# Fused attention and frequency layer: later weight requests, first keys and queries a tile sooner, and a new order of scores and value blocks at the end of the head

## The chip, the cores and the metric

One Trainium2 chip, all 8 cores. Each core computes one of the 8 batch entries, with the same program and no traffic between cores. The metric is the device time of the slowest core in microseconds (us).

## The reference

For every batch entry `x` (4096 tokens of 1024 numbers, float32):

```python
xn = _layernorm(x, axis=-1)
x = x + attn(xn, Wq, bq, Wk, bk, Wv, bv, Wo, bo) + ffn(xn, w_freq_real, w_freq_imag, bias)
```

`attn` is 16-head attention with 64 numbers a head: queries, keys and values by three 1024x1024 products, softmax of the scaled scores, the values weighted with it, and an output product. `ffn` takes a Fourier transform of each token, multiplies it with a complex 1024x1024 matrix, transforms back, keeps the real part and adds a bias. Since all of that is linear, the kernel builds one real 1024x1024 matrix on the chip and multiplies with it.

## The kernel before, in words

The program has one instruction stream for each engine (TensorE is `te`, ScalarE `sc`, VectorE `v`, SyncE `sp`, GpSimd `gp`), ordered by semaphores. The tokens stand in 32 tiles of 128. Work is cut into 64 groups (8 pairs of heads by 8 blocks of 512 queries) of 16 steps. A step makes scores for two blocks of 128 keys (`scores(u)`, lines 599 and 601), ScalarE takes their exponentials (`exps(u)`, line 749), and TensorE multiplies them with the values (`values(u)`, lines 614 and 616). The sums of the exponentials are added by VectorE (`add`, lines 904 and 908) or on TensorE (`sums`, line 636). Between these, TensorE works on "filler" jobs: keys `K`, queries `Q`, values `V`, and the pieces of the matrix of the second branch.

The **head** is the first 16 steps (about 122 us). It normalises and transposes x and makes the keys, queries and values that the first group needs. For tile t:

- SyncE requests the tile (line 984). There are 7 tile buffers, so tile t is requested once tile t-7 is normalised.
- VectorE takes its statistics in `stats(t)` (lines 781, 782, 786). ScalarE makes the reciprocal deviation for two tiles at once in `rstd(t)` (lines 715 and 721); `rstd(t)` waits for the statistics of tile t+1.
- VectorE normalises even tiles (`normed`, line 915), ScalarE odd ones (line 729).
- TensorE transposes the tile (`transposes(t)`, line 502), and ScalarE copies the result to `xnt` (line 761). ScalarE's row is: `normed(t+1)` if t is even, the copy of tile t, `exps(t-6)`, then `rstd(t+2)` if t is even. So the copy of tile 3 stands behind `rstd(4)`, which wants the statistics of tile 5.
- From t = 4 on TensorE also does the jobs `plan.head[t - 4]`: `K0` and `Q0` (the first keys and queries, 8 matmuls each, both out of tiles 0 to 3) at t = 4, one block of values `V` of 16 matmuls at t = 5 and 6, and so on by fours, and from t = 5 on `scores(t - 5)`.
- VectorE moves each `Q` and `V` out of PSUM in `consume(j)` (lines 797 and 802), ScalarE the keys (line 737).

VectorE's row in its loop is: for odd t `normed(t+1)` and a small helper; then from t = 5 on `consume` of the jobs `plan.head[t - 5]`; then `stats(t+3)`; then for even t from 8 on one `add`.

GpSimd issues the weight loads, which convert float32 to float16 on the way (lines 1042, 1048, 1057 and 1059, the bias rows of the output 1067 and 1068). Its first nine requests (keys, queries and values of the first pair, a bias row for the values in two parts, two bias rows `bz`, keys and queries of the second pair) go out one after the other with no wait but that for a memset. The tenth waits for the last keys of the head. Then come the loads of the frequency weights (`load_wf`, lines 1036 and 1037); the first waits for the last value block `V(0,15)`. VectorE's first two sums of these weights (`chore`, lines 835 and 839) stand in its row ahead of `copy_po(0)` (line 896), for which `values` of the second group waits.

At the end of the head TensorE does the last keys `k7`, then the last two value blocks `va` and `vb` between `scores(28)` to `scores(31)`. `values(24)` to `values(27)` stand among them. A plan with estimated costs sets the order from step 16 on; the change does not touch it.

Of the kernel before, what the change touches and what calls it, by code (L numbers as in the profile page):

```python
# [301 lines left out]
def build_nc():  # L302
    plan = Plan()
    jobs = plan.jobs
# [127 lines left out]
    with contextlib.ExitStack() as stack:  # L432
        def sem(name):
            return stack.enter_context(nc.semaphore(name))

        s_con = sem("consts_in")
        s_tw = sem("twiddles_in")
        s_x = [sem(f"x_in{i}") for i in range(NXT)]
# [14 lines left out]
        s_tp = sem("transposed")  # L453
        s_xt = sem("xnt")
        s_dft = sem("dft_sums")
        s_id = sem("identity_in")
        s_bz = sem("bias_rows_in")
# [37 lines left out]
        def _(te):  # L495
            def transposes(t):
                wait_normed(te, t)
                if t >= 1:
                    te.wait_ge(s_xt, t)
                for j in range(8):  # L500
                    at = 512 * (j % 2) + j // 2
                    last = te.transpose(ptr[:, j * 128:(j + 1) * 128],
                                        XN[t % 2][:, at:at + 509:4], ID)
                last.then_inc(s_tp, 1)
# [8 lines left out]
            def filler(j, i, halves=False):  # L513
                kind = jobs[j]
                b = pf[plan.bank[j]]
                if i == 0 and plan.before[j] is not None:
                    wait_consumed(te, plan.before[j])
                end = i == plan.n_slots(kind) - 1
                if kind[0] == "K":
                    p, tb = kind[1:]  # L520
                    if i == 0 and tb == 0:
                        te.wait_ge(s_wk[p % 2], (p // 2 + 1) * 16)
                    w = WKB[:, (p % 2) * 1024 + i * 128:(p % 2) * 1024 + (i + 1) * 128]
                    mm = product(b, w, XNT[:, i * T + tb * 512:i * T + (tb + 1) * 512],
                                 i == 0, end, halves)
                elif kind[0] == "Q":
                    p, tb = divmod(kind[1], 8)
                    if i == 0 and tb == 0:
                        te.wait_ge(s_wq[p % 2], (p // 2 + 1) * 16)
                    w = WQB[:, (p % 2) * 1024 + i * 128:(p % 2) * 1024 + (i + 1) * 128]  # L530
                    mm = product(b, w, XNT[:, i * T + tb * 512:i * T + (tb + 1) * 512],
                                 i == 0, end, halves)
                elif kind[0] == "V":
                    v, tt = kind[1:]
                    if i == 0 and tt == 0:
                        te.wait_ge(s_wv, (v + 1) * 48)
                    t, k = 2 * tt + i // 8, i % 8
                    mm = product(b[:, (i // 8) * 256:(i // 8 + 1) * 256],
                                 XNT[:, k * T + t * 128:k * T + (t + 1) * 128],
                                 WVB[:, k * 256:(k + 1) * 256], k == 0, k == 7, halves)  # L540
                elif kind[0] == "F":
                    t, h = divmod(kind[1], 2)
                    if i == 0 and kind[1] == 0:
                        te.wait_ge(s_con2, plan.con_ord[plan.where[("D2", 3, 1, 1)]] + 1)
                    if i < 8:
                        mm = product(b, XNT[:, i * T + t * 128:i * T + (t + 1) * 128],
                                     MM[:, i * 1024 + h * 512:i * 1024 + (h + 1) * 512],
                                     i == 0, False, halves)
                    else:
                        mm = product(b, EB, BZ[:, h * 512:(h + 1) * 512], False, True, halves)  # L550
                elif kind[0] == "D1":
                    r, a = kind[1:]
                    m, cc = divmod(i, 2)
                    if i == 0:
                        te.wait_ge(s_tw, 16)
                        te.wait_ge(s_dft, plan.chore_ord[("U", r % 2, a, 5 if r % 2 else 3)] + 1)
                    u = ub(r // 2, a)
                    mm = product(b, u[:, (2 * m + cc) * 128:(2 * m + cc + 1) * 128],
                                 tw(r, cc)[:, m * 256:m * 256 + 512], i == 0, end, halves)
                elif kind[0] == "D2":  # L560
                    r, nb, pp = kind[1:]
                    h, i2 = divmod(i, 4)
                    m, cc = divmod(i2, 2)
                    if i == 0:
                        te.wait_ge(s_dft, plan.chore_ord[("W", r, 9)] + 1)
                    v = vq(r // 2, 2 * pp + h)
                    col = cc * 512 + m * 256 + nb * 128
                    mm = product(b[:, h * 256:(h + 1) * 256], v[:, col:col + 128],
                                 tw(2 * pp + h, cc)[:, m * 256:(m + 1) * 256],
                                 i2 == 0, i2 == 3, halves)  # L570
                else:
                    t, h = divmod(kind[1], 2)
                    first = 6 if kind[0] == "O2" else 0
                    if i == 0:
                        te.wait_ge(s_wo, 16)
                        te.wait_ge(s_nrm, 3 * 48 if kind[0] == "O1" else 3 * (57 + t // 4))
                    c = first + i
                    mm = product(b, ot(c)[:, t * 128:(t + 1) * 128],
                                 XNT[:, c * T + h * 512:c * T + (h + 1) * 512],
                                 i == 0, end, halves)  # L580
                if end:
                    mm.then_inc(s_fil, 1)
# [73 lines left out]

            te.wait_ge(s_id, 16)
            for t in range(NTT):
                transposes(t)
                if t == 4:  # L660
                    te.wait_ge(s_con, 3 * 16)
                    te.wait_ge(s_bz, 2 * 16)
                if t >= 8 and t % 2 == 0:
                    values(t - 8)
                    values(t - 7)
                if t >= 4:
                    if t % 4 == 0:
                        te.wait_ge(s_xt, t)
                    for j in plan.head[t - 4]:
                        for i in range(plan.n_slots(jobs[j])):  # L670
                            filler(j, i)
                if t >= 5:
                    scores(t - 5)
            te.wait_ge(s_xt, NTT)
            k7, va, vb = (plan.head[NTT - 4 + i][0] for i in range(3))
            for i in range(8):
# [2 lines left out]
            values(24)  # L679
            values(25)  # L680
            scores(28)
            for i in range(16):
                filler(va, i)
            scores(29)
            values(26)
            values(27)
            scores(30)
            for i in range(16):
                filler(vb, i)
            scores(31)  # L690
            for s in range(NST, NSTEP):
                step(s)
            now, at = plan.open_at_end
# [79 lines left out]
        def _(v):  # L773
# [144 lines left out]
            def neg_mean_rstd(t):  # L918
                c = t % 8
                v.wait_ge(s_rs, t + 1)  # L920
                if t >= 8:
                    wait_normed(v, t - 8)
                v.scalar_tensor_tensor(NMR[:, c:c + 1], MV[:, 2 * c:2 * c + 1], -1.0,
                                       RSTD[:, c:c + 1], ALU.mult, ALU.mult).then_inc(s_nm, 1)
# [6 lines left out]
            for t in range(NTT + 5):  # L931
                if t % 2 and t + 1 < NTT:
                    normed(t + 1)
                    neg_mean_rstd(t + 2)
                if t == 5:
                    v.wait_ge(s_con, 3 * 16)
                    v.wait_ge(s_wv, 48)
                if 5 <= t:
                    for j in plan.head[t - 5]:
                        if j not in plan.key_ord:  # L940
                            consume(j)
                if t + 3 < NTT:
                    stats(t + 3)
                if t >= 8 and t % 2 == 0:
                    add((t - 8) // 2)
# [74 lines left out]
        def _(gp):  # L1020
# [24 lines left out]
            def load_wq(p):  # L1045
                if p >= 2:
                    gp.wait_ge(s_fil, fil(("Q", 8 * (p - 2) + 7)))
                gp.dma_start(out=WQB[:, (p % 2) * 1024:(p % 2 + 1) * 1024],
                             in_=wq_d[:, p, :]).then_inc(s_wq[p % 2], 16)
# [12 lines left out]

            load_wk(0)
            load_wq(0)
            load_wv(0)
            gp.wait_ge(s_ms, 1)
            gp.dma_start(out=BZ[0:1, :], in_=bo_d).then_inc(s_bz, 16)
            gp.dma_start(out=BZ[1:2, :], in_=fb_d).then_inc(s_bz, 16)
# [76 lines left out]
```

## Time and profile before

| | us |
|---|---|
| median of 3 runs | 2237.23 |
| lowest and highest | 2030.93 and 2254.7 |
| the profiled execution | 2030.67 |
| span of its slowest core (core 0), from the first to the last instruction | 2029.0 |
| spans of cores 0 to 7 | 2029.0, 2022.6, 2026.2, 2021.2, 2026.3, 2027.8, 2022.4, 2028.7 |
| ScalarE busy | 1946.5 (96%) |
| TensorE busy | 1908.8 (94%) |
| VectorE busy | 1602.4 (79%) |
| mean granted TensorE clock, core 0 | 0.996 |

The trace counts from the first instruction of the program on a core. In its rows PE is TensorE's matmuls, DVE VectorE, ACT ScalarE, POOL GpSimd, SP SyncE; `q` behind a name is the engine's sequencer. A queue q0 holds the DMAs that GpSimd issues, q1 those of SyncE. All views are of core 0 where nothing else is said.

### The profile page before, as it was taken

Reading aid. Unit: us, or ns where it says so; the run is one execution under the profiler, and the core shown is the slowest. Engines: PE = TensorE matmul, PEld = TensorE weight load, DVE = VectorE, ACT = ScalarE, POOL = GpSimd, SP = SyncE. Lnnn points to the kernel's source line nnn. Section 1 sums busy time; section 2 is a strip of 40 time slices with the busy share of each in tenths; the row PEclk is TensorE's granted clock in tenths of the full one; section 3 lists DMA queues with packets and bytes.
Section 4 is the critical chain, followed back from the end, with each engine's and each line's share of the span. In section 5 each row is a group of like instructions: output and inputs, shape, how many; then the busy total and the mean of one; then the engine's idle time right before and its main releaser. Section 6 shows DMA issues by size and latency. Waiting matters only on the chain.

```text
span 2029.0 us, 48542 instructions; the slowest of 8 cores (2021.2 to 2029.0 us)
## 1 busy us (share of the span) xinstructions
PE 1908.8 (94%) x15504; PEld 764.8 (38%) x15504; DVE 1602.4 (79%) x1845; ACT 1946.5 (96%) x2137; POOL 34.0 (2%) x67
## 2 busy tenths in 40 slices
PE   4989989999999999999999999999988999999997
PEld 2533333334444333444333333334433333333322
DVE  5956777587678888888888888888878888888787
ACT  4979899999999999999999999999999999999997
POOL 1001000000000000000000000000000000000000
PEclk9999999999999999999999999999999999999999
DMA  8543021100002121001121211210001333323674
GB/s 214 155 79 53 1 43 32 35 17 2 2 2 59 50 64 56 19 2 46 53 59 58 63 49 47 74 53 2 7 1 32 85 95 105 105 84 111 209 220 143
DMA packets 65997, 131.15 MB, mean 65 GB/s; under 512 B 7776, under 2 KB 8800, under 8 KB 65632
## 3 DMA queue, kind: packets, MB, share of 16 engines
q1 hardware_dynamic: 55440, 110.65, 17.2%
q0 software_dynamic: 9744, 17.31, 5.7%
q8 instruction: 142, 2.33, 0.5%
q14 instruction: 95, 0.78, 0.1%
q10 hardware_dynamic: 576, 0.09, 0.0%
HBM read 99.19 MB, written 46.14 MB: 72 GB/s over the span
## 4 chain that ended last, share of the span: by engine, by line
PE 67%; ACT 13%; issue 12%; DVE 6%; DMA 2%; ACTq 0%; DVEq 0%; POOL 0%; SPq 0%; POOLq 0%
PE pF L509 23%; PE pS L599 21%; PE pO L614 17%; ACT pbuf L749 13%; PE pF L636 3%; DVE psum_p L908 2%; DMA slots<-x 1%; PE pF L510 1%; DVE st L781 1%; DVE st L782 1%; DVE slots L813 1%; PE pS L601 1%; PE pS L508 0%; DMA wvb<-wi 0%; PE pO L616 0%
## 5 line engine op out<-in xcount | busy, mean ns | idle before, releaser
L749 ACT ACTIVATE pbuf<-pS 128x1024 f16<-128x1024 f32 x2048 | 1888.1, 1214 | 37.3 <-PE pS L601 26.9
L908 DVE TENSOR_TENSOR psum_p<-psum_p,pbuf 128x2048 f16<-128x2048 f16 x804 | 981.7, 1221 | 56.2 <-ACT pbuf L749 16.2
L599 PE MATMUL pS<-qbuf,kbuf 64*128 64x512 f16 x1888 | 620.0, 381 | 46.0 <-ACT pbuf L749 36.0
L614 PE MATMUL pO<-pbuf,slots 128*64 128x512 f16 x2048 | 622.9, 385 | 6.1 <-DVE po_copy L896 5.4
L601 PE MATMUL pS<-qbuf,kbuf 64*128 64x512 f16 x1888 | 628.0, 385 | 0.0
L616 PE MATMUL pO<-pbuf,slots 128*64 128x512 f16 x2048 | 624.0, 386 | 0.0
L599 PEld LDWEIGHTS pS<-qbuf,kbuf 64*128 64x128 f16 x1888 | 150.2, 93 | 522.1 <-issue 515.3
L614 PEld LDWEIGHTS pO<-pbuf,slots 128*64 128x64 f16 x2048 | 186.2, 109 | 254.5 <-issue 165.7
L616 PEld LDWEIGHTS pO<-pbuf,slots 128*64 128x64 f16 x2048 | 186.4, 109 | 0.0
L818 DVE TENSOR_TENSOR xh<-pF,xh 128x512 f32<-128x512 f32 x124 | 85.7, 691 | 89.1 <-PE pF L510 88.7
L601 PEld LDWEIGHTS pS<-qbuf,kbuf 64*128 64x128 f16 x1888 | 155.2, 93 | 0.0
L510 PE MATMUL pF<-slots,xnt 128*64 128x512 f16 x512 | 144.9, 385 | 0.0
L509 PE MATMUL pF<-slots,xnt 128*64 128x512 f16 x512 | 144.9, 385 | 0.0
L509 PE MATMUL pF<-xnt,slots 128*64 128x512 f16 x496 | 137.4, 382 | 6.6 <-DVE xnt L818 3.0
L510 PE MATMUL pF<-xnt,slots 128*64 128x512 f16 x496 | 138.6, 385 | 0.0
L509 PE MATMUL pF<-xnt,wqb 128*64 128x512 f16 x496 | 131.6, 385 | 2.1 <-DVE kbuf L793 1.2
L510 PE MATMUL pF<-xnt,wqb 128*64 128x512 f16 x496 | 131.7, 385 | 0.0
L509 PE MATMUL pF<-xnt,wkb 128*64 128x512 f16 x448 | 123.4, 384 | 2.0 <-DVE qbuf L797 1.4
L510 PE MATMUL pF<-xnt,wkb 128*64 128x512 f16 x448 | 123.6, 384 | 0.0
L509 PE MATMUL pF<-wvb,xnt 128*64 128x256 f16 x768 | 104.8, 275 | 0.0
L510 PE MATMUL pF<-wvb,xnt 128*64 128x256 f16 x768 | 104.8, 275 | 0.0
L896 DVE COPY po_copy<-pO 128x512 f32<-128x512 f32 x63 | 43.1, 685 | 77.4 <-PE pO L616 77.4
(100 smaller groups left out, 1879.7 us busy)
## 6 DMA issues: line engine op xcount, KB each, us to landing
part_scr<-xh SPq DMA_DIRECT2D x112, 256.0 KB, 2.1
slots<-x SPq DMA_DIRECT2D x32, 512.0 KB, 4.6
xh<-x SPq DMA_DIRECT2D x64, 256.0 KB, 3.1
xh<-part_scr SPq DMA_DIRECT2D x60, 256.0 KB, 2.8
xnt<-part_scr SPq DMA_DIRECT2D x52, 256.0 KB, 4.8
out<-xnt SPq DMA_DIRECT2D x52, 256.0 KB, 2.9
out<-xh SPq DMA_DIRECT2D x12, 256.0 KB, 2.8
wkb<-wk POOLq DMA_DIRECT2D x8, 256.0 KB, 7.3
```

Source lines behind the costliest of these rows:

```text
L509: te.matmul(b[0:64, :], w[:, 0:64], x, start=start, stop=stop, skip_group_check=True)
L510: return te.matmul(b[64:128, :], w[:, 64:128], x, start=start, stop=stop, tile_position=(0, 64), skip_group_check=True)
L599: te.matmul(b[:, 0:512], k[0:64, kc * 128:(kc + 1) * 128], q[0:64, :], start=True, stop=True)
L601: te.matmul(b[:, 512:1024], k[64:128, kc * 128:(kc + 1) * 128], q[64:128, :], start=True, stop=True, tile_position=(64, 0)).then_inc(s_sc, 1)
L614: te.matmul(b[0:64, :], v[:, 0:64], e[:, 0:512], start=(kc == 0), stop=(kc == 31), skip_group_check=True)
L616: mm = te.matmul(b[64:128, :], v[:, 64:128], e[:, 512:1024], start=(kc == 0), stop=(kc == 31), tile_position=(0, 64), skip_group_check=True)
L636: te.matmul(b[0:64, :], ONE, e[:, 0:512], start=start and n == 0, stop=stop and n == 1, skip_group_check=True)
L749: sc.activation(pbuf(s)[:, (u % 2) * 1024:(u % 2 + 1) * 1024], ps[sbuf_of(u)], AF.Exp, bias=-LN64, scale=0.125).then_inc(s_ex, 1)
L781: v.bn_stats(o[:, 0:6], x[:, 0:512]).then_inc(s_st, 1)
L818: op = v.tensor_tensor(row_buf(n), b, row_buf(n), ALU.add)
L896: v.tensor_copy(POS, po).then_inc(s_poc, 1)
L908: v.tensor_tensor(psb(g), psb(g), pbuf(s), ALU.add).then_inc(s_add, 1)
```

## The change: what it does

1. GpSimd waits for x tile 1 ahead of its third request (the weights for the values), and for 16 transposed tiles ahead of the two `bz` rows, which stand before keys and queries of the second pair. These four requests thus go out in the middle of the head.
2. TensorE does `K0` and `Q0` before the transposes of tile 4, as soon as tile 3 is copied. Its waits for the constants and the `bz` rows go to where they are first used.
3. VectorE moves `Q0` out at t = 4, before `stats(7)`, and no longer at t = 5, behind `normed(6)`.
4. At the end of the head `scores(29)` goes ahead of `va`, `scores(30)` in the middle of it, and `scores(31)` ahead of `vb`.

```diff
@@ TensorE, the loop of the head @@
             for t in range(NTT):
+                if t == 4:
+                    te.wait_ge(s_xt, t)
+                    for j in plan.head[0]:
+                        for i in range(plan.n_slots(jobs[j])):
+                            filler(j, i)
                 transposes(t)
-                if t == 4:
-                    te.wait_ge(s_con, 3 * 16)
-                    te.wait_ge(s_bz, 2 * 16)
...
-                if t >= 4:
+                if t >= 5:
...
@@ TensorE, the end of the head @@
+            te.wait_ge(s_con, 3 * 16)
             te.wait_ge(s_xt, NTT)
...
             scores(28)
-            for i in range(16):
+            scores(29)
+            for i in range(8):
                 filler(va, i)
-            scores(29)
+            scores(30)
+            for i in range(8, 16):
+                filler(va, i)
             values(26)
             values(27)
-            scores(30)
+            scores(31)
             for i in range(16):
                 filler(vb, i)
-            scores(31)
@@ VectorE @@
+                if t == 4:
+                    v.wait_ge(s_con, 3 * 16)
+                    consume(plan.where[("Q", 0)])
                 if t == 5:
-                    v.wait_ge(s_con, 3 * 16)
                     v.wait_ge(s_wv, 48)
-                if 5 <= t:
+                if 6 <= t:
                     for j in plan.head[t - 5]:
@@ GpSimd @@
             load_wq(0)
+            gp.wait_ge(s_x[1], 16)
             load_wv(0)
+            gp.wait_ge(s_tp, 16)
             gp.wait_ge(s_ms, 1)
```

A filler job of kind `F` waits for the constants and the `bz` rows before the first of its kind; this comes hundreds of us later.

TensorE's row from its start, before. The 40 matmuls on `identt` are the transposes of tiles 0 to 4, `wkb` is `K0`, `wqb` is `Q0`, `wvb` the first value block:

```order
L502 MATMUL pS<-identt,slots 128x128 x40
L508 MATMUL pF<-xnt,wkb 128x512 x8
L508 MATMUL pS<-xnt,wqb 128x512 x8
L502 MATMUL pS<-identt,slots 128x128 x8
L508 MATMUL pF<-wvb,xnt 128x256 x16
```

and now:

```order
L502 MATMUL pS<-identt,slots 128x128 x32
L508 MATMUL pF<-xnt,wkb 128x512 x8
L508 MATMUL pS<-xnt,wqb 128x512 x8
L502 MATMUL pS<-identt,slots 128x128 x16
L508 MATMUL pF<-wvb,xnt 128x256 x16
```

The transposes of tile 4 now stand behind `K0` and `Q0`; nothing else has moved there.

VectorE's row at the same place, before, from the statistics of tile 6 (the first three rows) to those of tile 8:

```order
L781 BN_STATS st<-slots 128x6
L782 BN_STATS st<-slots 128x6
L786 BN_AGGR mv<-st 128x2
L781 BN_STATS st<-slots 128x6
L782 BN_STATS st<-slots 128x6
L786 BN_AGGR mv<-st 128x2
L915 TENSOR_SCALAR slots<-slots,mv,rstd 128x1024
L923 SCALAR_TENSOR_TENSOR nmr<-mv,rstd 128x1
L797 TENSOR_SCALAR qbuf<-pS,bqkt 128x512
L781 BN_STATS st<-slots 128x6
```

and now (its lines are numbered 7 higher):

```order
L788 BN_STATS st<-slots 128x6
L789 BN_STATS st<-slots 128x6
L793 BN_AGGR mv<-st 128x2
L804 TENSOR_SCALAR qbuf<-pS,bqkt 128x512
L788 BN_STATS st<-slots 128x6
L789 BN_STATS st<-slots 128x6
L793 BN_AGGR mv<-st 128x2
L922 TENSOR_SCALAR slots<-slots,mv,rstd 128x1024
L930 SCALAR_TENSOR_TENSOR nmr<-mv,rstd 128x1
L788 BN_STATS st<-slots 128x6
```

The move of the queries out of PSUM has gone ahead of the statistics of tile 7 and of the normalising of tile 6.

TensorE's row at the end of the head, before, from `scores(28)` (the first two rows) on; `wvb` rows are `va` and `vb`:

```order
L599 MATMUL pS<-qbuf,kbuf 128x512
L601 MATMUL pS<-qbuf,kbuf 128x512
L508 MATMUL pF<-wvb,xnt 128x256 x16
L599 MATMUL pS<-qbuf,kbuf 128x512
L601 MATMUL pS<-qbuf,kbuf 128x512
L614 MATMUL pO<-pbuf,slots 64x512
L616 MATMUL pO<-pbuf,slots 64x512
L614 MATMUL pO<-pbuf,slots 64x512
L616 MATMUL pO<-pbuf,slots 64x512
L599 MATMUL pS<-qbuf,kbuf 128x512
L601 MATMUL pS<-qbuf,kbuf 128x512
L508 MATMUL pS<-wvb,xnt 128x256 x16
```

and now, from `scores(29)` on (lines numbered 2 higher):

```order
L601 MATMUL pS<-qbuf,kbuf 128x512
L603 MATMUL pS<-qbuf,kbuf 128x512
L508 MATMUL pF<-wvb,xnt 128x256 x8
L601 MATMUL pS<-qbuf,kbuf 128x512
L603 MATMUL pS<-qbuf,kbuf 128x512
L508 MATMUL pF<-wvb,xnt 128x256 x8
...
L601 MATMUL pS<-qbuf,kbuf 128x512
L603 MATMUL pS<-qbuf,kbuf 128x512
L508 MATMUL pS<-wvb,xnt 128x256 x16
```

Before, two pairs of score matmuls stood ahead of the last value block behind `scores(28)`; now there are three.

## Rows read from the trace of the kernel before

**Rows 1.** Chain that ended last, 0 to 140 us: start, duration, what.

```profile
13.73 24.04 DMA slots<-x
```

**Rows 2.** Chain that ended last, 100 to 135 us.

```profile
122.58 0.43 POOL wvb L1036
...
123.10 8.07 DMA wvb<-wi
...
132.67 0.69 DVE po_copy L896
...
133.50 0.60 PE pO L614
```

**Rows 3.** Busy time by stretch: length, PE, PEld, DVE, ACT, POOL, clock, DMA share, GB/s.

```profile
38.00:102.00 64.00, 57.86 (x492) 35.87 (x489) 57.63 (x108) 59.86 (x82) 0.00 (x0) 1.00 0.53 162
```

**Rows 4.** Waits, 38 to 102 us: who for whom, us in total, times, longest.

```profile
DVE st L781 <- DMA slots<-x: 0.6, 1, 0.6
```

**Rows 5.** Timeline, 26 to 45 us: start, duration, instruction, idle before it.

```profile
27.38 0.69 DVE L781 BATCH_NORM_STATS2 st<-slots 128x6 f32<-128x512 f32 x1 [1.66 <-DMA slots<-x]
...
29.57 1.01 ACT L761 ACTIVATE xnt<-pS 128x1024 f16<-128x1024 f16 x1
...
30.90 1.01 PE L502 MATMUL pS<-identt,slots 128*128 128x128 f16 x8 [4.16 <-DVE slots L915]
...
31.71 2.96 PE L508 MATMUL pF<-xnt,wkb 128*128 128x512 f16 x8
...
33.20 0.69 DVE L781 BATCH_NORM_STATS2 st<-slots 128x6 f32<-128x512 f32 x1 [0.97 <-DMA slots<-x]
...
34.51 1.89 PE L508 MATMUL pS<-xnt,wqb 128*128 128x512 f16 x8
...
35.66 0.81 DVE L915 TENSOR_SCALAR slots<-slots,mv,rstd 128x1024 f16<-128x1024 f32 x1 [0.86 <-ACT rstd L721]
...
36.51 0.75 DVE L797 TENSOR_SCALAR qbuf<-pS,bqkt 128x512 f16<-128x512 f32 x1
...
37.87 0.69 DVE L781 BATCH_NORM_STATS2 st<-slots 128x6 f32<-128x512 f32 x1 [0.61 <-DMA slots<-x]
...
42.66 0.81 DVE L915 TENSOR_SCALAR slots<-slots,mv,rstd 128x1024 f16<-128x1024 f32 x1 [0.97 <-ACT rstd L721]
```

**Rows 6.** DMA queues, 5 to 25 us: packets, MB, share of 16 engines.

```profile
q0 software_dynamic: 728, 1.20, 52.1%
```

**Rows 7.** The same, 25 to 30 us.

```profile
q1 hardware_dynamic: 237, 0.86, 53.2%
q0 software_dynamic: 244, 0.34, 49.6%
```

**Rows 8.** DMA issues, 0 to 5 us: KB, median us from issue to landing.

```profile
wvb<-wv POOLq DMA_DIRECT2D x1, 512.0 KB, 18.4
...
wqb<-wq POOLq DMA_DIRECT2D x1, 256.0 KB, 14.8
```

**Rows 9.** Timeline, 0 to 10 us, GpSimd's requests and the statistics of tile 1.

```profile
2.24 0.54 POOL L1048 DMA_DIRECT2D wqb<-wq  x1
...
2.76 0.55 POOL L1057 DMA_DIRECT2D wvb<-wv  x1
...
5.30 0.61 POOL L1042 DMA_DIRECT2D wkb<-wk  x1
...
7.77 0.69 DVE L781 BATCH_NORM_STATS2 st<-slots 128x6 f32<-128x512 f32 x1 [0.48 <-DMA slots<-x]
```

**Rows 10.** Timeline, 105 to 134 us.

```profile
116.39 1.93 ACT L749 ACTIVATE pbuf<-pS 128x1024 f16<-128x1024 f32 x2
116.74 0.37 PE L599 MATMUL pS<-qbuf,kbuf 64*128 64x512 f16 x1 [0.16 <-issue]
...
122.15 0.69 DVE L802 TENSOR_TENSOR slots<-pS,bvb 128x512 f16<-128x512 f32 x1 [2.36 <-PE pS L508]
...
131.27 0.95 DVE L835 TENSOR_TENSOR xh<-wvb 128x512 f16<-128x512 f16 x2 [8.43 <-DMA wvb<-wi]
```

**Rows 11.** The same places on core 3.

```profile
40.95 0.81 DVE L915 TENSOR_SCALAR slots<-slots,mv,rstd 128x1024 f16<-128x1024 f32 x1 [1.29 <-PE pS L502]
...
120.42 0.69 DVE L802 TENSOR_TENSOR slots<-pS,bvb 128x512 f16<-128x512 f32 x1 [2.36 <-PE pS L508]
```

**Rows 12.** The first frequency sums on core 1.

```profile
126.66 0.95 DVE L835 TENSOR_TENSOR xh<-wvb 128x512 f16<-128x512 f16 x2 [5.18 <-DMA wvb<-wi]
```

More of the change, by code:

```diff
@@ L543, in filler @@
                     if i == 0 and kind[1] == 0:
+                        te.wait_ge(s_con, 3 * 16)
+                        te.wait_ge(s_bz, 2 * 16)
                         te.wait_ge(s_con2, plan.con_ord[plan.where[("D2", 3, 1, 1)]] + 1)
@@ L673, in _ @@
                     scores(t - 5)
+            te.wait_ge(s_con, 3 * 16)
             te.wait_ge(s_xt, NTT)
```

## The prediction

> **What bounds the kernel now.** I read the page first: over the whole span ScalarE is busy 96% and TensorE 94%, so the steps after the head leave nothing for this change, which touches only the first 122 us. What it can do is let the part behind the head start sooner or later. So I read the head: the chain of waits, then the timeline where the chain turns, then the DMA queues, then other cores at the same places.
>
> The chain shows three stretches. From 13.73 us it is one transfer, x tile 8, which lands just before 37.87 [rows 1, 5]. From 38 to 102 us VectorE, ScalarE and TensorE form a ring; VectorE is busy 57.63 of 64 us [rows 3], and it waits for a tile once, for 0.6 us [rows 4]. At the end the chain is the last value block, then GpSimd's first request for frequency weights at 122.58, whose second half takes 8.07 us, then the first sums of these weights, then the copy of `pO` at 132.67, and TensorE goes on at 133.50 [rows 2].
>
> Does a shift of the head reach the end? Core 3 normalises tile 8 at 40.95 and core 0 at 42.66, 1.71 us apart; the last value block leaves PSUM at 120.42 and 122.15, 1.73 us apart [rows 5, 10, 11]. So a shift at 42 us is kept through the ring. Core 3 also has the shortest span, 2021.2 against 2029.0. I carry the shift to the end in full.
>
> **The later requests.** The values' weights are asked for at 2.76 us now; with the wait for tile 1, whose statistics start at 7.77 [rows 9], at about 7.8. That is 5 us later. But the queue of GpSimd still holds the keys' and queries' weights then: the latter were requested at 2.24 and took 14.8 us to land, to 17.0 [rows 8, 9]. The values' weights, requested at 2.76 with 18.4 us, end at 21.2, just behind. The two queues share the engines packet by packet (244 packets against 237 in 25 to 30 us [rows 7]), so what is in the queue behind the queries' weights does not slow x before 17 us, and a request at 7.8 is there in time to follow without a gap. I take zero for tiles 2 to 5. Bounds: if the requests come 5 us late into a queue that has run dry, or need long to start, tile 5 gains at most the time of all packets of the values' weights and their bias. The q0 queue took 52.1% of 20 us, 10.4 us, for 1.20 MB [rows 6]; 0.50 MB of values' weights and 0.13 MB of bias rows are 0.63/1.20 of this, 5.5 us. On the other side, a late landing of these weights costs nothing until it passes 38 us, where the first value block is made; landed at 21.2, plus 5, leaves 12 us.
>
> The keys and queries of the second pair and the `bz` rows leave the first 40 us. That lets tiles 7 and 8 land earlier by up to their share, about 4 us (0.5 MB at the same price per MB). It is worth something only if VectorE is ready for them, which the next part denies. In the middle of the head they meet a queue with room: DMA share 0.53 [rows 3], and only one wait for a tile of 0.6 us [rows 4]. Cost zero. Their first use is behind step 16.
>
> The Trainium skill (SBUF — State Buffer, "SBUF: two separate sides") says that GpSimd can't write the descriptors of its DMAs while VectorE runs an operation that uses both ports. Here the request at 5.30 beside VectorE's statistics took 0.61 us against 0.54 to 0.55 with VectorE idle [rows 9], so the trace shows no such stop. By the rule the values' weights could start later than I say, which would move the result toward the first rival below.
>
> **K0 and Q0 sooner on TensorE.** Both need tile 3 in `xnt`. Its copy starts at 29.57, since it stands behind the `rstd` that wants the statistics of tile 5, which landed at 27.38, and ends at 30.58 [rows 5]. Before, transposes of tile 4 came first (30.90), K0 at 31.71 and Q0 ended at 34.51 + 1.89 = 36.40. Now K0 starts at about 30.65. From K0's start to Q0's end were 4.69 us. K0's eight matmuls took 2.96 us and Q0's eight 1.89, so TensorE was slow at first; without the 8 transposes ahead of it two more matmuls fall into the slow stretch, and each costs about 0.21 more: 5.1 us. Q0 ends at 35.75 (bound below 35.35, with 4.69 again). TensorE thus gains 0.65 us.
>
> **Q0's move on VectorE.** This is the step I expect to cost. Before, VectorE used the time in which TensorE made K0 and Q0: statistics of tile 7 at 33.20, tile 6 normalised at 35.66, then Q0 out at 36.51, tile 8's statistics at 37.87. Now Q0's move stands ahead of tile 7's statistics, and VectorE waits for it from about 32.2 to 35.85 with tile 7 at hand. Behind this wait stand the statistics of tile 7, hence `rstd(6)` on ScalarE, hence tile 6 and 7, hence everything. Added up with the distances of rows 5: Q0's move at 35.75 + 0.11 = 35.86; it takes 0.66 until the next can start: tile 7's statistics at 36.52; from there to normalising tile 6 were 35.66 - 33.20 = 2.46: 38.98; from there to the next statistics 36.51 - 35.66 = 0.85, since Q0 no longer stands there: tile 8's statistics at 39.83; from there to normalising tile 8 were 42.66 - 37.87 = 4.79: 44.62. Before it was 42.66. The front of the head thus ends 1.96 us later. Tile 8 would have been there at 37.87 or earlier, so its earlier landing is of no use. Bounds with x as before: +1.6 (Q0 ends at 35.35) and +2.4 (the 0.4 us the other way).
> The transposes of tile 4 also come behind Q0, at about 35.8, and tile 4's copy at 36.5. This is hidden: value block 0 needs it, and can be done by 40.1, before VectorE asks for it at 41.4. If that cover were gone, each us late there would be a us.
>
> **The end of the head.** ScalarE takes exponentials 27 and 28 in 116.39 to 118.32 [rows 10]. `scores(29)` may start only when 27 is done, at about 117.4, and TensorE is free at 117.06 after `scores(28)` (0.32): it waits 0.4 us, where before it went on with `va`. Then also one more pair of score matmuls, 0.32 us, stands ahead of `vb`. So `vb` ends 0.7 us later, and with it the request for the frequency weights at 122.58 that the chain hangs on. What is won is that exponentials 29 to 31 run about 1 us sooner; but ScalarE has to stop behind them anyway until the copy of `pO` [rows 2], so I count nothing. Bounds: 0 if the wait and the pair hide, +1.1.
>
> **The sum.** 2.0 + 0.7 = 2.7 us on core 0: span 2029.0 + 2.7 = 2031.7. The profiled execution took 2030.67, 1.67 more than its span: 2033.4 us. This is 9% below the median of the three runs, 2237.23, because the profiled execution lies there too; it agrees with the lowest of them, 2030.93. The forecast is for a run like these two.
>
> **Rivals.**
> First, x does arrive sooner: the q0 queue runs dry before the values' weights are asked for, and tile 5 lands up to 5.5 us earlier. For it: q0 and q1 take turns and q0's packets took half the engines' time [rows 6, 7]. Against it: q0 held 17 us of work. Then all of the front moves by that: 2.0 - 5.5 + 0.7 = -2.8 us, 2027.9 us, a gain, though one within 2%. It decides from 2.7 us of earlier landing of tile 5.
> Second, slower still: the first load of frequency weights is drawn out. VectorE waited 8.43 us for it on core 0 and 5.18 on core 1, which asked earlier [rows 10, 12]. All eight cores ask for the same rows; when cores are brought closer together (the early ones lose most from Q0's wait), more of them load at once. Priced at that difference once more, 3.25 us: 2036.6 us. It counts from the first us by which that wait grows beyond 8.43. The opposite, core 0 with the 5.18 of core 1, gives 2030.1.
> Third, the wait at Q0 is there but is made good in the ring, since VectorE has 6.4 idle us in 64: then only the 0.7 stays, 2031.4. Against it stand the 1.71 and 1.73 us of cores 0 and 3.
>
> **How the numbers follow.** The forecast has 0.5, the first rival 0.2, the second 0.2, the third 0.1. The range goes from below the first rival's full price to above the second's, with about a us for scatter between runs: 2026.5 to 2039. About 2% (41 us) can be told from no change in a measurement of this kernel; no case comes near it, and 41 us is a third of the head. Faster by more than 2%: 0.01; within: 0.97; slower: 0.02.
>
> **What would show it.** In the changed kernel's profile: VectorE idle some 3.5 us ahead of Q0's move (L804), which starts at about 35.9; tile 8's statistics at 39.8 without a wait for a DMA; tile 8 normalised at 44.6; tile 5's statistics at 27.4 as before; GpSimd's four late requests near 70 us with no wait of VectorE for x; `vb` ended at about 124.7; the copy of `pO` near 135.4. I am wrong if tile 5's statistics start before 26 us, if tile 8 is normalised before 43 us, or if the wait for the first frequency weights differs from 8.4 us by more than 2.

## The result, and the profile after

| | before | after |
|---|---|---|
| median of 16 runs each, us | 2030.99 (2029.19 to 2254.7) | 2036.05 (2033.22 to 2259.36) |
| profiled execution, us | 2030.67 | 2035.74 |
| its slowest core, span | core 0, 2029.0 | core 6, 2034.1 |

The ratio of after to before is 1.0021, with a 95% interval of 1.0012 to 1.003: 4.3 us slower (2.4 to 6.1). That is within the 2%, as forecast, and 1.6 us more than the 2.7 us of the forecast. Some executions of every kernel are some per cent longer, with a lower granted clock on one die, and the ratios here and below leave them out; some others are only about 10 us longer, with two cores at a granted clock of 0.98, and stay in.

The forecast was added up for core 0, the slowest core before. That core is not the slowest now: its span is 2026.7, 2.3 less than before, though its front is longer, since tile 5 landed 1.3 us sooner on it (26.06 instead of 27.38) and its wait for the first frequency weights was 5.20 us instead of 8.43. Which core is slowest changes with such scatter, so below I compare slowest cores for the mechanism and means of all cores for the sizes.

I read the front of the head first. The timeline of core 6, its slowest core, with the same columns as [rows 5]:

```profile
27.05 0.69 DVE L788 BATCH_NORM_STATS2 st<-slots 128x6 f32<-128x512 f32 x1 [2.12 <-DMA slots<-x]
...
30.50 3.57 PE L508 MATMUL pF<-xnt,wkb 128*128 128x512 f16 x8 [4.69 <-ACT xnt L768]
...
33.87 2.31 PE L508 MATMUL pS<-xnt,wqb 128*128 128x512 f16 x8
...
36.02 0.61 PE L502 MATMUL pS<-identt,slots 128*128 128x128 f16 x8
36.29 0.75 DVE L804 TENSOR_SCALAR qbuf<-pS,bqkt 128x512 f16<-128x512 f32 x1 [4.39 <-PE pS L508]
36.72 1.02 ACT L768 ACTIVATE xnt<-pS 128x1024 f16<-128x1024 f16 x1 [4.94 <-PE pS L502]
36.96 0.68 DVE L788 BATCH_NORM_STATS2 st<-slots 128x6 f32<-128x512 f32 x1
...
38.64 0.29 ACT L722 ACTIVATE lnv<-mv,epsb 128x2 f32<-128x2 f32 x1 [0.89 <-DVE mv L793]
39.02 0.20 ACT L728 ACTIVATE rstd<-lnv 128x2 f32<-128x2 f32 x1
39.17 0.69 ACT L744 ACTIVATE kbuf<-pF,bqkt 128x512 f16<-128x512 f32 x1
...
40.10 1.91 PE L508 MATMUL pF<-wvb,xnt 128*128 128x256 f16 x16 [1.60 <-ACT kbuf L744]
...
40.20 0.69 DVE L788 BATCH_NORM_STATS2 st<-slots 128x6 f32<-128x512 f32 x1
...
45.70 0.81 DVE L922 TENSOR_SCALAR slots<-slots,mv,rstd 128x1024 f16<-128x1024 f32 x1 [1.31 <-PE pS L502]
```

Cores differ by some us in when x lands, so I count from the start of tile 5's statistics (27.05 here, 27.38 in [rows 5]). Q0's move stands 9.24 us behind it and waited 4.39 us; tile 8's statistics stand 13.15 behind it (10.49 before), and tile 8 normalised 18.65 (15.28 before). The first value block (40.10) waited for the move of K0 (L744), which stands on ScalarE behind `rstd(6)` (38.64 and 39.02). `rstd(6)` itself waited 0.89 us for VectorE's statistics of tile 7, with the copy of tile 4 (36.72) done.

On two cores there is more. The windows of core 0 and core 3 of the changed kernel, the same stretch; the number behind POOL is TensorE's granted clock:

```profile
core 0: us, PE busy (x) PEld busy (x) DVE busy (x) ACT busy (x) POOL busy (x), PEclk, DMA share, GB/s
36.00:40.00 4.00, 1.82 (x20) 1.60 (x21) 3.04 (x7) 3.01 (x6) 0.00 (x0) 1.00 0.01 1
40.00:42.00 2.00, 2.00 (x23) 1.47 (x21) 1.57 (x4) 0.89 (x2) 0.00 (x0) 1.00 0.71 258
```
```profile
core 3: us, PE busy (x) PEld busy (x) DVE busy (x) ACT busy (x) POOL busy (x), PEclk, DMA share, GB/s
36.00:40.00 4.00, 2.21 (x19) 1.80 (x20) 2.86 (x7) 3.02 (x6) 0.00 (x0) 0.89 0.08 20
40.00:42.00 2.00, 2.00 (x12) 0.92 (x10) 0.72 (x2) 0.19 (x1) 0.00 (x0) 0.50 1.03 242
```

On core 3 the granted clock is at 0.50 of full speed, 1.2 GHz, from 40 to 42 us, in the middle of the first value block, which thus takes 2.93 us instead of 1.91:

```profile
38.40 2.93 PE L508 MATMUL pF<-wvb,xnt 128*128 128x256 f16 x16 [1.60 <-ACT kbuf L744]
```

Core 5 does the same. From tile 8's statistics to tile 8 normalised there are 7.06 and 7.05 us on these two cores and 5.5 on each of the other six.

The chain of waits at the end of the head, core 6 of after, to hold against [rows 2]:

```profile
126.52 0.43 POOL wvb L1045
126.94 0.09 issue
127.03 8.44 DMA wvb<-wi
135.57 0.44 DVE xh L842
...
136.97 0.69 DVE po_copy L903
```

The timeline there, against [rows 10]; TensorE waits for an exponential ahead of `scores(29)`, as forecast:

```profile
119.76 0.37 PE L601 MATMUL pS<-qbuf,kbuf 64*128 64x512 f16 x1 [0.16 <-issue]
...
120.57 0.37 PE L601 MATMUL pS<-qbuf,kbuf 64*128 64x512 f16 x1 [0.42 <-ACT pbuf L756]
...
126.08 0.69 DVE L809 TENSOR_TENSOR slots<-pS,bvb 128x512 f16<-128x512 f32 x1 [2.04 <-PE pS L508]
```

From `scores(28)` to the last value block's move there are 6.32 us, 5.41 before. Everything behind it is later by as much.

The later requests, GpSimd's timeline and the DMA issues of core 6:

```profile
2.24 0.54 POOL L1057 DMA_DIRECT2D wqb<-wq  x1
7.79 0.53 POOL L1066 DMA_DIRECT2D wvb<-wv  x1 [5.01 <-DMA slots<-x]
```
```profile
wvb<-wv POOLq DMA_DIRECT2D x1, 512.0 KB, 13.4
```
```profile
69.63 0.71 POOL L1078 DMA_DIRECT2D bz<-bo_row  x1 [60.25 <-PE pS L502]
```

The values' weights are asked for at 7.79 and land 13.4 us later, at 21.2. In [rows 8, 9] they were asked for at 2.76 and landed at 2.76 + 18.4 = 21.2. The request came 5 us later and the data at the same time.

With the rows of all eight cores of the two profiled executions, as means in us. Among the cores of one kernel the start of tile 5's statistics varies by about 2 us, the distance from there to tile 8's statistics by 1.5, and the last one, to the copy of `pO`, by nearly 4 (7.0 to 10.9), so a mean tells more than one core:

| | before | after | difference |
|---|---|---|---|
| tile 5's statistics start | 26.96 | 26.23 | -0.73 |
| from there to tile 8's statistics | 10.20 | 13.03 | +2.83 |
| from there to tile 8 normalised | 5.07 | 5.89 | +0.82 |
| from there to `scores(28)` | 74.10 | 74.13 | +0.03 |
| from there to the last value block's move | 5.40 | 6.32 | +0.92 |
| from there to the copy of `pO` | 8.72 | 9.14 | +0.42 |
| the copy of `pO` starts | 130.44 | 134.74 | +4.30 |
| span | 2025.52 | 2029.55 | +4.03 |

The 4.3 us by which the copy of `pO` is later are the 4.0 of the spans and the 4.3 of the times. The front of the head gives 3.65 us of it, less 0.73 by which tile 5 landed sooner; the end of the head gives 0.92, and the distance to the copy of `pO` 0.42.

### The profile page after: what moved, and what is told of

Read it like the earlier page. It is cut to its first block, busy times and chain, and to the rows that moved or that the text cites. A ratio compares the mean times of both kernels' runs of the same rounds, so it can differ in the third digit from the quotient of the medians.

```text
span 2034.1 us, 48545 instructions; the slowest of 8 cores (2025.5 to 2034.1 us)
## 1 busy us (share of the span) xinstructions
PE 1910.0 (94%) x15504; PEld 764.6 (38%) x15504; DVE 1603.0 (79%) x1845; ACT 1946.4 (96%) x2137; POOL 34.2 (2%) x67
## 3 DMA queue, kind: packets, MB, share of 16 engines
q1 hardware_dynamic: 55440, 110.65, 17.4%
## 4 chain that ended last, share of the span: by engine, by line
PE 67%; ACT 13%; issue 12%; DVE 6%; DMA 2%; ACTq 0%; DVEq 0%; SPq 0%; POOL 0%; POOLq 0%
PE pF L509 23%; PE pS L601 21%; PE pO L616 17%; ACT pbuf L756 13%; PE pF L638 3%; DVE psum_p L915 2%; DMA slots<-x 1%; PE pF L510 1%; DVE slots L820 1%; DVE st L788 1%; PE pF L508 1%; PE pS L603 1%; DVE st L789 1%; PE pS L508 0%; DMA wvb<-wi 0%
```

## The experiments

All times are against the kernel before, run beside it on the same chip. "Distance" is the mean over the eight cores from tile 5's statistics to tile 8 normalised. Four kernels whose front is that of before have 15.27, 15.48, 15.54 and 15.56 (15.46 on the mean), and late_end, a fifth, 15.62, so a difference of 0.3 us in it means nothing.

**The later requests alone** (req_only): part 1 of the change, with the waits of TensorE moved to where they are used.

```diff
             load_wq(0)
+            gp.wait_ge(s_x[1], 16)
             load_wv(0)
+            gp.wait_ge(s_tp, 16)
```

> The kernel before with only the requests moved (values' weights behind tile 1, bz rows and second pair's weights behind 16 transposes). My theory: tile 5's statistics start within 1 us of before on the same core (25.8 to 28.1), tiles 7 and 8 land about 30 instead of 33 to 38, TensorE and VectorE still make Q0 beside tile 7's statistics, so tile 8 is normalised 15.3 us behind the start of tile 5's statistics or up to 1 us less: time -1 to 0 us against before. Rival (the requests themselves cost, by their packets in the middle of the head): VectorE waits for x between 66 and 84 us, time +1 us or more.

Distance 15.54, the copy of `pO` at 130.51 (130.44 before), tile 5's statistics at 25.91 on the mean. Median 2034.94 us, ratio 1.0024 (1.0008 to 1.0041). Six of its twelve times lie between 2028.4 and 2029.9 and five near 2040, and in the profiled execution, one of those five, cores 6 and 7 have a granted clock of 0.983 and 0.982 and spans of 2037.7 and 2039.2, while the other six have 2024.7 on the mean (2025.5 for the eight of before). So the time can't decide here. The head shows nothing that the requests cost or give.

**The end alone** (end_only): part 4 of the change.

```diff
             scores(28)
+            scores(29)
...
-            scores(29)
             values(26)
             values(27)
-            scores(30)
+            scores(31)
             for i in range(16):
                 filler(vb, i)
-            scores(31)
```

> The kernel before with only the new order of scores and value blocks at the end of the head. My theory: from scores(28) to the move of the last value block out of PSUM 6.3 us instead of 5.4, request for the frequency weights and copy of pO 0.9 us later, time +0.9 us (0 to +1.5). Rival (earlier exponentials 29 to 31 pay): time below before, -0.5 us or less.

Median 2031.81, ratio 1.0016 (0.9992 to 1.004): the time alone tells nothing. From `scores(28)` to the last value block's move it is 6.32 us on each core against 5.40 on each core of before: +0.92, on the upper side of the 0.7 of the forecast.

**The front alone** (front_only): parts 2 and 3.

> The kernel before with only K0 and Q0 ahead of the transposes of tile 4 and Q0's move ahead of tile 7's statistics; all requests as before, end as before. My theory: tile 8 is normalised 18.2 to 18.7 us behind the start of tile 5's statistics, against 15.3 before; time +3 us (+2 to +3.5), most of the changed kernel's +4.3. Rival (the loss needs the moved requests or the end): less than +1 us.

Median 2033.03, ratio 1.0012 (1.0001 to 1.0023), +2.4 us. Distance 18.90, above the range expected; one core of eight (core 6, 19.55) has the lowered clock. The front makes the kernel slower by itself. The time is too coarse to say whether by more than the 2.0 us of the forecast (its interval is 0.2 to 4.7 us); the distance says +3.4.

**VectorE's move alone** (dve_only): part 3 without part 2, so Q0's move goes ahead of tile 7's statistics, and TensorE makes K0 and Q0 where it did before.

```diff
+                if t == 4:
+                    v.wait_ge(s_con, 3 * 16)
+                    consume(plan.where[("Q", 0)])
                 if t == 5:
-                    v.wait_ge(s_con, 3 * 16)
                     v.wait_ge(s_wv, 48)
-                if 5 <= t:
+                if 6 <= t:
```

> The kernel before with only Q0's move on VectorE ahead of tile 7's statistics; TensorE's row as before. Read from the profile by the distance from the start of tile 5's statistics to the normalising of tile 8 (mean of 8 cores: before 15.3, both edits of the front 18.9). My theory: VectorE's wait for Q0 holds tile 7's statistics and all behind them, 17.9 to 18.7 us. Rival (the loss comes only from the transposes of tile 4 behind Q0 on TensorE): 15.3 to 15.8.

Distance 20.10, more than both parts together (18.90); one execution, 2035.31 us. Q0's move stands 9.78 us behind tile 5's statistics on the mean, 9.28 in front_only, and from tile 8's statistics to tile 8 normalised there are 6.41 against 5.70. Its slowest core, core 1:

```profile
39.36 0.69 ACT L737 ACTIVATE kbuf<-pF,bqkt 128x512 f16<-128x512 f32 x1
...
40.30 2.54 PE L508 MATMUL pF<-wvb,xnt 128*128 128x256 f16 x16 [3.49 <-ACT kbuf L737]
...
47.16 0.81 DVE L915 TENSOR_SCALAR slots<-slots,mv,rstd 128x1024 f16<-128x1024 f32 x1 [1.94 <-ACT rstd L721]
```

The same core from 42 to 43 us, with the columns of the windows above:

```profile
42.00:43.00 1.00, 1.00 (x6) 0.41 (x4) 0.10 (x2) 0.09 (x1) 0.00 (x0) 0.50 0.89 262
```

TensorE stands still for 3.49 us for K0's move, and the clock is at 0.50 afterwards. Five of the eight cores show the low clock. The expectation was too low since it had neither K0's move nor the clock in it.

**TensorE's order alone** (pe_only): part 2 without part 3. VectorE takes tile 7's statistics first, as before.

```diff
             for t in range(NTT):
+                if t == 4:
+                    te.wait_ge(s_xt, t)
+                    for j in plan.head[0]:
+                        for i in range(plan.n_slots(jobs[j])):
+                            filler(j, i)
                 transposes(t)
```

> The kernel before with only K0 and Q0 ahead of the transposes of tile 4 on TensorE; VectorE's row as before. Same distance. Theory A (a second path I left out: the copy of tile 4 waits for those transposes, and the reciprocal deviation of tiles 6 and 7 stands behind it on ScalarE): 17.5 to 18.4 us. Theory B (only VectorE's order costs, as the prediction has it): 14.6 to 15.5, since Q0 is made sooner.

Distance 17.74, where the prediction would have the 15.3 of before or less; 2032.78 us in one execution. Core 5, its slowest:

```profile
36.41 0.61 PE L502 MATMUL pS<-identt,slots 128*128 128x128 f16 x8
...
37.12 1.02 ACT L766 ACTIVATE xnt<-pS 128x1024 f16<-128x1024 f16 x1 [5.20 <-PE pS L502]
38.04 0.29 ACT L720 ACTIVATE lnv<-mv,epsb 128x2 f32<-128x2 f32 x1
...
38.80 0.81 DVE L920 TENSOR_SCALAR slots<-slots,mv,rstd 128x1024 f16<-128x1024 f32 x1 [4.53 <-ACT rstd L726]
```

ScalarE stands for 5.20 us at the copy of tile 4, whose transposes now come behind K0 and Q0. `rstd(6)`, ready in terms of statistics since 34.3, stands behind that copy in ScalarE's row, and VectorE waits 4.53 us for it before it normalises tile 6. So moving tile 4's transposes is enough to delay the front by 2.3 us (17.74 against 15.46, the mean of the four), though VectorE's row is that of before.

**K0's move sooner** (k0_soon): parts 2 and 3, and ScalarE moves K0 at t = 4, behind `normed(5)` and ahead of the copy of tile 4, no longer at t = 5, behind `rstd(6)`.

```diff
-                if t >= 5 and t % 4 == 1:
+                if t >= 9 and t % 4 == 1:
                     first_keys(t // 4 - 1)
                 if t % 2 == 0 and t < NTT:
                     normed(t + 1)
+                if t == 4:
+                    first_keys(0)
```

> Both edits of the front (requests and end as before), and K0's move on ScalarE brought from behind the reciprocal deviation of tiles 6 and 7 to ahead of tile 4's copy. Same distance. Theory (the first value block waits for K0's move, since both use one bank of PSUM, and this costs the last 0.7 us that the prediction missed): 18.0 to 18.4 us, and the first value block starts right behind the transposes of tile 5. Rival (the 0.7 us come from ScalarE's exponentials): 18.8 to 19.1.

Distance 17.72 against 18.90 and 18.92. To tile 8's statistics there are 12.94 us, as before that edit (13.20 and 13.03), and from there to tile 8 normalised 4.79 on each core, where after has 5.50 on six cores and 7.05 on two. That is also less than the 5.11 that seven of the eight cores of before have. The distance is below the range expected: beside the 0.7 us, front_only has 0.2 on the mean from its core with the lowered clock, and 0.26 more up to tile 8's statistics. Core 6:

```profile
34.12 0.69 ACT L742 ACTIVATE kbuf<-pF,bqkt 128x512 f16<-128x512 f32 x1 [2.03 <-PE pF L508]
...
37.46 0.61 PE L502 MATMUL pS<-identt,slots 128*128 128x128 f16 x8 [1.26 <-ACT xnt L768]
37.91 1.91 PE L508 MATMUL pF<-wvb,xnt 128*128 128x256 f16 x16
```

TensorE goes from tile 5's transposes to the first value block without a pause, and no core has the lowered clock there. Cores 0 and 6 have it later, from 46 to 50 us (a mean granted clock of 0.57 on core 0), and need 75.0 us from tile 8 normalised to `scores(28)` where the other six need 74.2. One execution took 2033.69 us.

**The frequency chores later** (late_chores): the kernel before, but the planner gives VectorE no sums of frequency weights before step 20.

```diff
         def chore_ready(c, s):
+            if s < 20:
+                return False
```

> The kernel before with the sums of the frequency weights planned from step 20 on instead of step 16 (one line in the plan), nothing else. My theory (the first frequency load is on the path, since its sums stand in VectorE's row ahead of the copy of pO): VectorE's copy of pO starts near 125 instead of 127 to 133 us, TensorE has no idle stretch of 5 us there, time -4 to -6 us. Rival (the stall only moves to the next thing that waits, or is given back in the ring later): -1 to 0 us.

Median 2024.22, ratio 0.9974 (0.9963 to 0.9984): 5.3 us faster (3.2 to 7.5). The copy of `pO` starts at 124.6 to 127.7, on the mean at 126.30 instead of 130.44. Core 4, its slowest, VectorE's row:

```profile
122.75 0.69 DVE L804 TENSOR_TENSOR slots<-pS,bvb 128x512 f16<-128x512 f32 x1 [2.36 <-PE pS L510]
127.67 0.69 DVE L898 COPY po_copy<-pO 128x512 f32<-128x512 f32 x1 [4.23 <-PE pO L618]
```

The copy now waits for its own operand. It stands 4.92 us behind the last value block's move on every core, so in before the wait for the frequency weights cost what goes beyond that, 3.8 us on the mean.

**Both: later chores and the new end** (late_end).

> The kernel before, with the late chores of late_chores and with the new order at the end of the head; nothing else. Theory (the new end order costs 0.9 us wherever the path runs through vb and the copy of pO, and late_chores has not moved the path): the last value block leaves PSUM 6.3 us behind scores(28) on every core, the copy of pO starts 0.9 us later than in late_chores against tile 5's statistics, and the time is 0.9 us above late_chores, some 4 to 5 us below before. Rival (once the frequency weights are there in time, the end of the head waits for the exponentials 29 to 31, which the new order makes a us sooner): the copy of pO no later than in late_chores, and the time at or below late_chores. It counts if the copy of pO comes less than 0.4 us later on the mean of the cores.

6.32 us from `scores(28)` to the last value block's move; the copy of `pO` on the mean at 127.21, 0.91 later than in late_chores, at the same `scores(28)` (115.97 in both). Median 2025.9, ratio 0.9954 (0.9921 to 0.9988); late_end and late_chores ran on different chips, so the 1.7 us between the two medians is no measurement. By the profile the new order costs its 0.9 us with or without the frequency weights in the way: the rival falls.

**Everything that helps** (best): later requests; K0 ahead of the transposes of tile 4 and Q0 behind them; K0's move sooner on ScalarE; `rstd(4)` behind the copy of tile 3 instead of ahead of it; the chores later; the end as before.

```diff
+                if t == 4:
+                    te.wait_ge(s_xt, t)
+                    for i in range(8):
+                        filler(plan.head[0][0], i)
                 transposes(t)
                 if t == 4:
...
+                    for i in range(8):
+                        filler(plan.head[0][1], i)
...
-                if t % 2 == 0 and t + 2 < NTT:
+                if t == 3:
+                    rstd(4)
+                if t != 2 and t % 2 == 0 and t + 2 < NTT:
                     rstd(t + 2)
```

> Later requests, sums of the frequency weights from step 20 on, and a front in which tile 3's copy stands ahead of the reciprocal deviation of tiles 4 and 5, K0 ahead of and Q0 behind the transposes of tile 4, K0's move ahead of tile 4's copy, and Q0's move on VectorE where it was before; end as before. Theory: same distance 12.9 to 14.5 us, time -7 to -9 us against before, 1 to 2 below the kernel with the later sums alone (-6). Rival (the front's gain is lost in a wait for tile 7 or 8): distance 15.0 or more, -6 us.

Median 2023.05, ratio 0.9966 (0.9952 to 0.9979): 6.9 us faster, just below the 7 to 9 that were expected. Distance 14.27, the copy of `pO` at 124.70. Core 0, its slowest:

```profile
25.59 0.70 DVE L794 BATCH_NORM_STATS2 st<-slots 128x6 f32<-128x512 f32 x1
...
27.96 3.56 PE L510 MATMUL pF<-xnt,wkb 128*128 128x512 f16 x8 [1.37 <-ACT xnt L772]
...
31.33 0.64 PE L504 MATMUL pS<-identt,slots 128*128 128x128 f16 x8
...
40.12 0.81 DVE L928 TENSOR_SCALAR slots<-slots,mv,rstd 128x1024 f16<-128x1024 f32 x1 [0.97 <-ACT rstd L730]
```

K0 starts 2.37 us behind tile 5's statistics (3.45 in after, 4.33 in [rows 5]), and tile 4's transposes come right behind it.

**The same without the later requests** (best_noreq).

```diff
-            gp.wait_ge(s_x[1], 16)
             load_wv(0)
-            gp.wait_ge(s_tp, 16)
```

> The kernel best without the moved requests: the values' weights and bias rows are asked for at the start again, as in before. Theory (the queue of GpSimd still holds the keys' and queries' weights when the values' weights are asked for, so their request can come early or late): from tile 5's statistics to tile 8 normalised 14.0 to 14.8 us as in best (14.27), the time within 1 us of best, 6 to 8 below before. Rival (the values' weights, bias rows and second pair's weights take the engines from tiles 7 and 8, which best uses as soon as they land): a wait of VectorE for tile 7 or 8, the distance at 15.3 or more, and the time at least 1 us above best.

Distance 14.42, median 2023.87, ratio 0.995 (0.9918 to 0.9983). VectorE waits for tile 7 or 8 on two cores, for 0.15 to 0.28 us at a time, as here on core 4:

```profile
38.47 0.69 DVE L794 BATCH_NORM_STATS2 st<-slots 128x6 f32<-128x512 f32 x1 [0.28 <-DMA slots<-x]
```

So even in the front that uses tiles 7 and 8 soonest, the later requests change the distance by no more than some tenths. The distance can't show when tile 5 lands: its statistics start at 26.57 here and at 25.85 in best, 0.72 apart, and the copy of `pO` at 125.75 and 124.70. Kernels with the same requests differ by as much (26.01 to 26.96), and the two ran on different chips, so a gain from an earlier tile 5 is neither shown nor excluded.

## Why the prediction came out as it did

The forecast was 2033.4 us, +2.7, and within its range; measured are +4.3 (2.4 to 6.1) by the ratio and 2035.74 in the profiled execution. Point by point:

- **The end of the head, +0.7**: right in place and mechanism, 0.2 us too small. The wait of 0.42 us ahead of `scores(29)` and the longer way to `vb` are there; it measured +0.92, on all eight cores and in three kernels. About 0.1 of the rest is that `va` is split: its two halves take 0.99 and 0.97 us until the next matmul can start, where the whole took 1.85.
- **The later requests, 0**: right. The values' weights landed at 21.2 us, asked for at 2.76 or at 7.79. The queue of GpSimd still held the queries' weights, which landed at 17.4. Tile 5's statistics start 0.7 us sooner on the mean, but the nine kernels without the moved requests have means of 26.01 to 26.96, the three with them 25.85 to 26.23: a gain of some tenths is not excluded and not shown. The first rival (5.5 us) is out. The sign named for it, tile 5 before 26 us, could not decide: three cores of after lie below 26 (25.18 to 25.97), but so does one of before (25.79).
- **A shift is carried to the end**: right. From tile 8 normalised to `scores(28)` there are 74.10 and 74.13 us; the third rival is out.
- **The first frequency load**: VectorE's wait for it is 8.80 us on core 6 and 7.04 on the mean, 6.63 before. The second rival wanted more than 8.4 + 1 and is out; 0.4 us on the mean is within the scatter of the kernels whose end is untouched (6.55 to 7.34).
- **The front, +2.0 (1.6 to 2.4)**: here the prediction failed. The runs show +3.4 for both parts in front_only (18.90 against 15.46) and +3.65 in after (18.92 against 15.27). "This is the step I expect to cost", VectorE's wait for Q0, is there: 4.39 us on core 6, with tile 7's statistics behind it. But the sum put at nothing, or took over, what the runs show as 1.7 us more.

First, **the 4.79 us from tile 8's statistics to tile 8 normalised**, 0.82 of the 1.7. I took them over from [rows 5] and did not ask what lies inside. The first value block goes to the same PSUM buffer `pF` as K0 and waits for K0's move, which stands behind `rstd(6)`. With `rstd(6)` late, this stretch becomes 5.50 us; on the two cores with the lowered clock 7.06. On the mean it is 5.89 against 5.07. k0_soon moves this one instruction and has 4.79 on every core.

Second, **core 0's own wait**, 0.54. [Rows 5] have 0.61 us of wait for x ahead of tile 8's statistics, so from Q0's move to these statistics there were 1.36 us, and part of the new delay fell into that wait. The other seven cores of before had no such wait there and 0.67 us; after has 3.9 on every core.

Third, **Q0 ready later than forecast**, 0.33. The forecast let K0 start 3.27 us behind tile 5's statistics and K0 and Q0 take 0.41 longer; K0 starts 3.45 behind, and they take 0.56 longer on the mean (5.56 against 5.00). Core 6 shows the mechanism: all eight matmuls of K0 ran at the slow pace (3.57 us), and some of Q0, from 30.50 to 36.18. But cores 2 and 7 of before had all eight of K0 slow too (3.59 and 3.62), so most of the difference between core 6 and the 4.69 of [rows 5] is scatter.

On core 6 the distances behind tile 5's statistics are: Q0's move 9.24 us, where the forecast had 8.48 (35.86 - 27.38), which is 0.76 more; tile 8's statistics 13.15 against 12.45, 0.70 more; tile 8 normalised 18.65 against 17.24, 1.41 more, so 0.70 by Q0 and 0.71 by K0's move.

There is a wrong reason too that did not show in the time. **"This is hidden"**, said of the copy of tile 4, held the copy only against value block 0. But ScalarE works in order, and `rstd(6)` stands right behind that copy. In pe_only, where VectorE's row is untouched, this alone costs 2.3 us. In the changed kernel the copy is covered all the same, by VectorE's own delay: on each of the eight cores `rstd(6)` waited another 0.9 us for the statistics of tile 7. That it was covered was luck, not the reason given. It does limit what taking back the costly step is worth: without Q0's early move only about 1.2 us would come back (18.90 to 17.74), as the copy takes over.

That the total of the forecast is off by no more than 1.6 us is partly luck as well: the front and the end cost 1.9 more than the forecast, the wait for the frequency weights 0.4, and tile 5 landed 0.73 sooner on the mean, which no run ties to the change.

On the rule that I cited from the Trainium skill (SBUF — State Buffer, "SBUF: two separate sides"), that GpSimd can't write descriptors during some operations of VectorE: the request at 7.79 us, beside statistics, took 0.53 us, and the one at 69.63, beside a normalising, 0.71 against 0.50 for the next. No run here shows more of it than these tenths.

## What to carry to other kernels

When an instruction is moved earlier on one engine, look at what it is moved past, and then at the in-order neighbours of everything that waits for that: here, in pe_only, eight transposes behind two products held a copy, the copy held a small `rstd` for another tile, and the `rstd` held VectorE; and in the changed kernel the late `rstd` held the move that frees a PSUM buffer. A distance taken over from the old trace is safe only if every wait inside it keeps its releaser, and a wait that one core has and its neighbours lack makes that core a poor one to add up on. And before a chain is shortened at its start, look at which wait ends it last: two lines that kept frequency sums out of the first 20 steps gave more (5.3 us) than all work on the front (the copy of `pO` at 124.70 in best, at 126.30 with the later sums alone).

## What the hardware showed that I had not expected

- A request to a DMA queue that still holds earlier transfers came 5 us later here at no cost: 18.4 us to landing became 13.4, beside queries' weights that landed at 17.0 and 17.4. The Trainium skill (DMA: Bandwidth & Descriptors, "Queues, rings and completion order") says that an engine takes turns between its queues packet by packet; the trace agrees, with 244 packets of one queue against 237 of the other in 25 to 30 us [rows 7]. What counted for the values' weights was how much stood ahead of them in GpSimd's own queue.
- TensorE's granted clock fell to 0.50 for a few us on two cores of after, one of front_only and five of dve_only between 38 and 46 us, and on two cores of k0_soon and two of best_noreq between 42 and 50 us. The engine had worked little just before: on core 1 of dve_only it had stood still for 3.49 us. But core 0 of after had worked as little (1.82 of 4 us, core 3 2.21) and kept its clock, so what decides is open. The price was 1.56 us on a core of after (7.06 instead of 5.50) and 0.8 on one of k0_soon. On the cores that are hit, a wait of TensorE in the head thus cost more than its own length.
- K0's matmuls took 0.45 us each, twice what the same shape takes later, while the profile gives a granted clock of 1.00 for that stretch. The duration of a matmul is the better witness here; why the two differ stays open.
